# Token maximum spread by a broadcast turn, and new step orders in the middle and last turn of a vision-transformer block with soft mixture of experts

## The chip, the cores and the metric

The kernel runs on all 8 cores of one Trainium2 chip. 64 images are split into 8 per core; each core runs the same program and no core waits for another. The time is device microseconds of the slowest core. Three executions of the kernel before gave 479.2, 479.64 and 481.42 us, so the median is 479.64 us.

## The reference

```
h = patches @ W.T + b, class token in front, + positions; cls_tok in front     (64, 198, 192)
h = h + attn(layernorm(h))      12 heads of 16, causal, softmax over keys
x = layernorm(h)
logits = x . phi_n              (64, 198 tokens, 64 experts x 16 slots = 1024)
D = softmax(logits, over tokens)       C = softmax(logits, over the 1024 slots)
Xs = D.T x                      per expert and slot
Ys = gelu(LN_n(Xs) @ w1_n + b1_n) @ w2_n + b2_n
h = h + C Ys
```

All in float32. D's softmax subtracts the maximum of each slot over the tokens, C's the maximum of each token over the 1024 slots. That second one is what the change touches: the "token maximum".

## The kernel before, in words

An image has 198 tokens, kept as two halves of 99. The kernel has two stages. In the first, `all_turns` walks the images in turns (L1197): turn i holds the attention of image i (steps `a.*`), the embedding and q/k of image i+1 (`e.*`), and the routing (`m.*`) of image i-1. Turn -1 has only `e`, turn 0 `a` and `e`, turns 1 to 6 all three, and turn 7 (the last) `a` and `m`, and behind them the routing of image 7 as `z.*`. Each engine runs its own list of steps, written by hand: `PE_ORDER`, `ACT_ORDER`, `DVE_ORDER` (L968 to L975) for turns 1 to 6, and `PE_LAST`, `ACT_LAST`, `DVE_LAST` (L984 to L992) for turn 7. GpSimd's order stands in the code of `run_pool` (L1167). The lists of different engines meet only through semaphores. The second stage is a loop over 32 pairs of experts, and a last combination with C.

The steps that matter here, with the line of their main instruction:

- `a.s0`, `a.s1`, `a.s2`: scores of four heads each on PE (L491), masked by DVE (L669, L673) and reduced to minima (L679), then exponentials on ACT (L583). PE's next scores wait until DVE has masked the last ones (`S_masked`), since they share four PSUM banks. `a.s0` of turn i also waits for `h2_ready` of turn i-1, as bank 3 is shared with the projection.
- `a.p0` to `a.p2`: probabilities turned on PE (L505), copied by ACT (L592). `a.w0`, `a.w1`: weighed values (L526, L529); DVE's `a.weigh*` divides them (L693 to L706). `a.proj`: projection on PE (L541), residual on DVE (L715, sets `h2_ready`) and statistics.
- `e.norm1` on DVE (L628) gives xn1, which PE turns in `e.turn1` (L430); `e.q0` to `e.q2` (L457) follow, and DVE's `e.spread0`, `e.spread1` (L640, L644) set `qk_spread`. `e.k` on DVE (L653, L656) makes the parts of q and k.
- `m.l0`, `m.l2` on PE: logits (L766, L771), copied by ACT in four steps `m.l0` to `m.l3` (L847). DVE takes slot maxima in `m.slot0` to `m.slot2` (L901); `slot0` waits until two copies are made, the others until three and four. The slot maximum is subtracted by GpSimd for the first half of the slots (`pool_shift`, L1163, waits for `slot0`) and by DVE for the rest (`m.shift1`, `m.shift2`, L910). PE's `m.dturn` (L808) turns all this; it waits for GpSimd's half, DVE's half and `qk_spread`. ACT takes exponentials (L868).
- `m.x0` to `m.x3`: dispatch on PE (L834), reciprocal on DVE (L963), scaled copy on ACT (L890). `m.x2` waits for ACT's copy of `m.x0`, `m.x3` for that of `m.x1`. `n.x3` is `m.x3` of the turn before, done one turn later.
- Token maximum: DVE's `m.tokpart` (L937 to L943) reduces the slots of one partition, PE's `m.tokmax` (L785) turns the result, DVE's `m.tokmax` (L950) reduces it to one column of 99 for each half, and then makes two diagonal matrices of it (L954). PE's `m.spread` multiplies a matrix of ones by them (L794): in each of the 128 rows stand the 99 maxima. ACT copies them (`m.spread`, L854) and GpSimd subtracts them (`pool_combine`, L1151); ACT's `m.combine` takes exponentials (L860). For image 7 this is done in the expert loop, at p = 2 and p = 4.
- In `z.*` of the last turn the four quarters go one by one: DVE's `z.c0` to `z.c3` (L919, L923; `c1` waits until two copies are made, and so on), PE's `z.d0` to `z.d3` (L818), ACT's exponentials (L876), PE's `z.x*`. ACT's scaled copy of `z.x0` lets SyncE move the rows to `ein`; statistics, norm (L1373) and PE's first turn of the expert stage (L1288) follow, then `z.x3` and the first hidden products (L1306, L1319).

SyncE issues the moves of `xs`, the store of the shifted logits and the weight loads, in a program that the change leaves as it is.

## Time and profile before

| | |
|---|---|
| median of three executions | 479.64 us |
| the profiled execution | 478.74 us |
| its span (slowest core, core 1) | 476.9 us |
| PE busy | 456.3 us, 96% of the span |
| DVE busy | 336.3 us, 71% |
| ACT busy | 234.3 us, 49% |
| POOL busy | 94.6 us, 20% |
| a middle turn, embedding to embedding | 30.8 us, six of them |
| the cores' spans | 472.1 to 476.9 us |

The profiled execution is 1.8 us longer than its span, and 0.9 us under the median. The profile names instructions by the line of the kernel; PE is matmul and PEld its weight load, which overlap. Gaps are shown in brackets, with the instruction that ended them.

### The profile page before, as it was taken

Reading aid. Unit: us, or ns where it says so; the run is one execution under the profiler, and the core shown is the slowest. Engines: PE = TensorE matmul, PEld = TensorE weight load, DVE = VectorE, ACT = ScalarE, POOL = GpSimd, SP = SyncE. Lnnn points to the kernel's source line nnn. Section 1 sums busy time; section 2 is a strip of 40 time slices with the busy share of each in tenths; the row PEclk is TensorE's granted clock in tenths of the full one; section 3 lists DMA queues with packets and bytes.
Section 4 is the critical chain, followed back from the end, with each engine's and each line's share of the span. In section 5 each row is a group of like instructions: output and inputs, shape, how many; then the busy total and the mean of one; then the engine's idle time right before and its main releaser. Section 6 shows DMA issues by size and latency. Waiting matters only on the chain.

```text
span 476.9 us, 10110 instructions; the slowest of 8 cores (472.1 to 476.9 us)
## 1 busy us (share of the span) xinstructions
PE 456.3 (96%) x3914; PEld 421.9 (88%) x3914; DVE 336.3 (71%) x883; ACT 234.3 (49%) x584; POOL 94.6 (20%) x110
## 2 busy tenths in 40 slices
PE   8899999999999999999989979899999999999996
PEld 7798889888888898988968779799999999999996
DVE  3696989898889888888944648766587587435211
ACT  1364686667767767678682534343333333343000
POOL 1330115233152132510510041211102102000000
PEclk9999999999999999999988979999999999999999
DMA  8610002705414051120395429999999999941111
GB/s 207 211 48 2 1 1 78 208 18 147 124 48 140 1 142 46 35 102 1 112 272 167 151 64 303 346 300 278 316 314 299 335 320 271 260 109 48 29 41 33
DMA packets 20647, 70.69 MB, mean 148 GB/s; under 512 B 2456, under 2 KB 13576, under 8 KB 16376
## 3 DMA queue, kind: packets, MB, share of 16 engines
q1 hardware_dynamic: 19352, 68.83, 48.0%
q10 hardware_dynamic: 1248, 1.22, 1.0%
q8 instruction: 31, 0.51, 0.4%
q14 instruction: 16, 0.13, 0.1%
HBM read 51.34 MB, written 6.08 MB: 120 GB/s over the span
## 4 chain that ended last, share of the span: by engine, by line
PE 80%; DVE 11%; ACT 3%; issue 3%; DMA 2%; SPq 0%; POOL 0%; DVEq 0%; ACTq 0%
PE ps L1338 12%; PE ps L1306 10%; PE ps L1432 9%; PE ps L834 9%; PE ps L417 5%; PE ps L1319 5%; PE ps L505 4%; PE ps L541 4%; PE ps L457 3%; PE ps L808 3%; PE ps L766 3%; DVE xn L628 2%; PE ps L1288 2%; PE ps L526 2%; DMA posb<-in_pos 2%
## 5 line engine op out<-in xcount | busy, mean ns | idle before, releaser
L1350 ACT ACTIVATE hid<-ps,b1T 128x128 f32<-128x128 f32 x192 | 53.0, 375 | 85.8 <-PE ps L1338 47.5
L583 ACT ACTIVATE S<-S,mn 99x99 f32<-99x99 f32 x192 | 61.8, 408 | 8.9 <-DVE mn L679 8.9
L1338 PE MATMUL ps<-wbuf,hid 128*128 128x192 f32 x384 | 65.2, 326 | 0.0
L1338 PEld LDWEIGHTS ps<-wbuf,hid 128*128 128x128 f32 x384 | 62.0, 190 | 0.2 <-ACT hid L1350 0.2
L1387 DVE TENSOR_SCALAR xs<-ps,gT,bT 128x128 f32<-128x128 f32 x96 | 32.1, 403 | 37.0 <-PE ps L1288 37.0
L1151 POOL TENSOR_TENSOR Td<-LT,tok_bc 128x396 f32<-128x396 f32 x32 | 36.0, 1153 | 80.6 <-ACT tok_bc L854 80.6
L1306 PE MATMUL ps<-xs,wbuf 128*128 128x128 f32 x384 | 51.0, 284 | 0.0
L834 PE MATMUL ps<-xn,E 99*128 99x193 f32 x256 | 49.0, 336 | 0.3 <-ACT E L868 0.2
L1306 PEld LDWEIGHTS ps<-xs,wbuf 128*128 128x128 f32 x384 | 47.4, 196 | 2.0
L834 PEld LDWEIGHTS ps<-xn,E 99*128 99x128 f32 x256 | 43.0, 194 | 1.6 <-ACT E L868 1.2
L890 ACT ACTIVATE xs<-ps,rz 128x192 f32<-128x192 f32 x64 | 23.3, 415 | 31.9 <-DVE rz L963 31.9
L679 DVE TENSOR_REDUCE mn<-S 99x4 f32<-99x396 f32 (+1 forms) x48 | 34.8, 768 | 0.8
L505 PE MATMUL ps<-ident,S 99*99 99x99 f32 x288 | 30.1, 254 | 2.1 <-ACT PT L592 1.8
L592 ACT ACTIVATE PT<-ps 99x1188 f32<-99x1188 f32 x24 | 27.8, 1160 | 7.3 <-PE ps L505 7.3
L505 PEld LDWEIGHTS ps<-ident,S 99*99 99x99 f32 x288 | 27.3, 168 | 4.4 <-issue 2.8
L417 PE MATMUL ps<-wbuf 128*99 128x192 f32 x168 | 28.9, 329 | 0.0
L417 PEld LDWEIGHTS ps<-wbuf 128*99 128x99 f32 x168 | 26.8, 166 | 0.6
L1398 DVE COPY ys<-ps 128x384 f32<-128x384 f32 x32 | 17.9, 559 | 13.1 <-PE ps L1338 13.1
L1319 PE MATMUL ps<-xs,wbuf 64*128 64x128 f32 x384 | 26.0, 281 | 0.4 <-DVE xs L1387 0.4
L766 PE MATMUL ps<-xn2T,phiT 128*128 128x198 f32 x128 | 25.1, 338 | 1.4 <-ACT xn2T L550 0.7
L1319 PEld LDWEIGHTS ps<-xs,wbuf 64*128 64x128 f32 x384 | 22.8, 187 | 2.6 <-issue 0.8
L1421 POOL TENSOR_TENSOR eve<-emv,eps_ln 128x8 f32<-128x8 f32 (+1 forms) x9 | 4.8, 530 | 99.9 <-DVE emv L1367 99.9
(131 smaller groups left out, 835.8 us busy)
## 6 DMA issues: line engine op xcount, KB each, us to landing
wbuf<-in_w SPq DMA_DIRECT2D x32, 1152.0 KB, 10.5
ein<-xs SPq DMA_DIRECT2D x32, 192.0 KB, 2.6
combine_scratch<-Td SPq DMA_DIRECT2D x6, 792.0 KB, 6.4
ein<-ys SPq DMA_DIRECT2D x24, 193.0 KB, 10.5
wbuf<-in_xT SPq DMA_DIRECT2D x7, 594.0 KB, 8.4
wbuf<-combine_scratch SPq DMA_DIRECT2D x4, 792.0 KB, 13.7
LT<-combine_scratch SPq DMA_DIRECT2D x2, 792.0 KB, 13.0
cys<-ys SPq DMA_DIRECT2D x8, 193.0 KB, 8.9
```

Source lines behind the costliest of these rows:

```text
L417: mm = pe.matmul(ps[0:TT, embed_bank(i), t * EMB:(t + 1) * EMB], xT[i % 2][:, k, t * TT:(t + 1) * TT], WT[:, k, :], start=(k == 0), stop=( ...
L505: mm = pe.transpose(ps[0:TT, c, g * TT:(g + 1) * TT], S[:, HG * j + g, c * TT:(c + 1) * TT], ident[0:TT, 0:TT])
L583: p = act.activation(s, s, ACT.Exp, bias=mn[:, t, n:n + 1], scale=-1.0)
L679: m = dve.tensor_reduce(mn[:, t, HG * j:HG * (j + 1)], s[:, :, t * TT:(2 * t + 1) * TT], AX.X, ALU.min)
L766: pe.matmul(ps[:, logits_bank(i, k + b), u * TOK:(u + 1) * TOK], phiT[:, b, 2 * (k + b) + u, :], xn2T[:, b, :], start=(u == 0), stop=False)
L834: mm = pe.matmul(ps[:, 6 + k % 2, (j % 2) * (EMB + 1):(j % 2 + 1) * (EMB + 1)], E[0:TT, t, j * 128:(j + 1) * 128], xn2(i)[:, t, :], start= ...
L1151: u_ = pool.tensor_tensor(Td(i)[:, j:j + 2, :], LT(i)[:, j:j + 2, :], tok_bc[:, :].unsqueeze(1).broadcast_to([128, 2, TOK]), ALU.subtract)
L1306: mm = pe.matmul(ps[:, hidden_bank(p, u), m * 128:(m + 1) * 128], w[:, 2 * u, m * 128:(m + 1) * 128], x[:, 2 * u, :], start=(first and m = ...
L1319: mm = pe.matmul(ps[:, hidden_bank(p, u), m * 128:(m + 1) * 128], w[half, 1, m * 128:(m + 1) * 128], x[half, 1, :], start=(first and m == ...
L1338: mm = pe.matmul(ps[:, out_bank(p), u * EMB:(u + 1) * EMB], hid[p % 2][:, u, c, :], ew2[p % NW][:, u, c, :], start=(c == 0), stop=(c == HC ...
L1350: g = act.activation(hid[p % 2][:, u, m, :], ps[:, hidden_bank(p, u), m * 128:(m + 1) * 128], ACT.Gelu, bias=b1T[:, m, 2 * p + u:2 * p + u ...
L1432: mm = pe.matmul(ps[0:TT, combine_bank(n) + t, 0:YW], CT_all[i][:, j, t * TT:(t + 1) * TT], cys[j // 2][:, i, j % 2, :], start=(j == 0), s ...
```

## The change

The diff, cut to its core. `ones`, `tok_diag` and `tdiag_ready` go. The spread on PE turns one column of `tok_max`, read 128 times, against the identity, where it was a product of ones and a diagonal. DVE's `m.tokmax` ends with the reduction. The six lists get new orders, and GpSimd's order is written as a list, which is the order that it had.

```diff
-            pool.memset(ones[:, :], 1.0).then_inc(pool_set, 1)
-            pool.wait_ge(pool_set, 5)
+            pool.wait_ge(pool_set, 4)
...
             def tokmax_spread(pe, i):
-                pe.wait_ge(tdiag_ready, i + 1)
+                pe.wait_ge(tmax_ready, i + 1)
                 for t in range(2):
-                    mm = pe.matmul(ps[:, tokmax_bank(i), 256 + t * TT:256 + (t + 1) * TT], ones[:, :], tok_diag[:, t, :],
-                                   start=True, stop=True)
+                    mm = pe.transpose(ps[:, tokmax_bank(i), 256 + t * TT:256 + (t + 1) * TT],
+                                      tok_max[:, t:t + 1].broadcast_to([TT, 128]), ident[0:TT, 0:TT])
                 mm.then_inc(tbc_ready, 1)
...
             def tokmax(dve, i):
                 dve.wait_ge(tpartT_ready, i + 1)
+                wait_past(dve, tbc_ready, i)
                 dve.tensor_reduce(tok_max[:, :], ps[0:TT, tokmax_bank(i), 0:256].rearrange("p (t n) -> p t n", t=2), AX.X,
                                   ALU.max).then_inc(tmax_ready, 1)
-                dve.wait_ge(tmax_ready, i + 1)
-                for t in range(2):
-                    d = dve.tensor_scalar(tok_diag[:, t, :], ident[0:TT, 0:TT], tok_max[:, t:t + 1], None,
-                                          ALU.mult)
-                d.then_inc(tdiag_ready, 1)
...
-        PE_ORDER = ["a.s0", "a.v", "n.x3", "a.s1", "e.embed0", "e.embed1", "m.turn2", "a.s2", "m.l0", "a.p0", "m.l2",
+        PE_ORDER = ["n.x3", "a.s0", "a.v", "a.s1", "e.embed0", "e.embed1", "m.turn2", "a.s2", "m.l0", "a.p0", "m.l2",
                     "e.turn1", "a.p1", "e.q0", "e.q1", "e.q2", "a.w0", "m.dturn", "a.p2", "m.tokmax", "m.x0", "a.w1",
-                    "m.spread", "m.x1", "a.proj", "m.x2"]
-        ACT_ORDER = ["a.s0", "m.turn2", "a.s1", "m.l1", "m.l0", "a.p0", "m.l2", "m.l3", "e.turn1", "a.p1", "a.s2",
+                    "m.spread", "m.x1", "m.x2", "a.proj"]
+        ACT_ORDER = ["a.s0", "m.turn2", "a.s1", "m.l0", "a.p0", "m.l1", "m.l2", "m.l3", "e.turn1", "a.p1", "a.s2",
                      "m.dturn", "a.p2", "e.qk", "m.spread", "m.x0", "m.x1", "m.combine", "m.x2", "e.v", "m.x3"]
-        DVE_ORDER = ["a.s0", "n.x3", "m.norm2", "a.s1", "e.embed", "a.s2", "m.slot0", "e.norm1", "m.slot1", "m.slot2",
-                     "m.shift1", "m.shift2", "e.spread0", "e.spread1", "m.tokpart", "a.weigh0", "m.tokmax",
-                     "a.weigh1", "m.x0", "e.k", "m.x1", "a.proj", "m.x2"]
+        DVE_ORDER = ["a.s0", "n.x3", "m.norm2", "a.s1", "e.embed", "a.s2", "e.norm1", "m.slot0", "m.slot1", "m.slot2",
+                     "m.shift1", "m.shift2", "e.spread0", "e.spread1", "m.tokpart", "a.weigh0", "m.x0", "m.tokmax",
+                     "a.weigh1", "m.x1", "e.k", "m.x2", "a.proj"]
+        POOL_ORDER = ["e.rstd", "m.shift0", "m.combine", "e.hb", "a.rstd"]
...
         PE_LAST = ["a.s0", "a.v", "n.x3", "a.s1", "m.turn2", "a.s2", "m.l0", "a.p0", "m.l2", "a.p1", "a.p2", "a.w0",
                    "m.dturn", "a.w1", "m.x0", "a.proj", "m.x1", "m.x2", "m.x3", "z.turn2", "z.l0", "z.l2", "z.d0",
-                   "m.tokmax", "z.d1", "z.x0", "z.d2", "m.spread", "z.d3", "z.x1", "z.x2"]
-        ACT_LAST = ["a.s0", "m.turn2", "a.s1", "m.l1", "m.l0", "a.p0", "a.s2", "m.l2", "a.p1", "m.l3", "a.p2",
-                    "m.dturn", "m.x0", "m.x1", "m.x2", "z.turn2", "m.x3", "z.l0", "z.l1", "z.d0", "z.l2", "z.d1",
-                    "z.l3", "z.x0", "m.spread", "z.d2", "z.d3", "z.x1", "z.x2", "z.x3"]
-        DVE_LAST = ["a.s0", "n.x3", "m.norm2", "a.s1", "a.s2", "m.slot0", "m.slot1", "m.slot2", "m.shift2",
-                    "m.shift1", "a.weigh0", "a.weigh1", "m.x0", "a.proj", "m.x1", "z.norm2", "m.x2", "m.x3",
-                    "m.tokpart", "z.c0", "z.c1", "m.tokmax", "z.c2", "z.x0", "z.c3", "z.x1"]
+                   "m.tokmax", "z.x0", "z.d1", "m.spread", "z.x1", "z.d2", "z.x2", "z.d3"]
+        ACT_LAST = ["a.s0", "m.turn2", "a.s1", "m.l0", "m.l1", "a.p0", "a.s2", "a.p1", "m.l2", "m.l3", "a.p2",
+                    "m.dturn", "m.x0", "m.x1", "m.x2", "z.turn2", "m.x3", "z.l0", "z.d0", "z.l3", "z.l2", "z.x0",
+                    "m.spread", "z.l1", "z.d1", "z.d2", "z.x1", "z.d3", "z.x2", "z.x3"]
+        DVE_LAST = ["a.s0", "n.x3", "m.norm2", "a.s1", "a.s2", "m.slot0", "m.slot1", "m.slot2", "m.shift1",
+                    "m.shift2", "a.weigh0", "a.weigh1", "m.tokpart", "m.x0", "a.proj", "m.x1", "m.x2", "z.norm2",
+                    "m.x3", "z.c0", "z.c1", "z.x0", "m.tokmax", "z.c2", "z.c3", "z.x1"]
```

`z.c1` waits for a count of two copies. In ACT's new list the second copy made is that of the last quarter (`z.l3`), and its own quarter is copied later (`z.l1`): from `z.l3` on, `z.c1` may start.

## Rows read from the trace of the kernel before

**Rows 1.** Spans of the cores: two of the eight.
```profile
core 1: 476.9 us, clock 0.985
...
core 6: 472.5 us, clock 0.996
```

**Rows 2.** Timeline of a middle turn, PE, core 1: start us, us, instructions, gap before.
```profile
107.61 0.30 PE L491 MATMUL ps<-k_high,qT 32*99 32x100 f32 x4
...
109.53 1.47 PE L834 MATMUL ps<-xn,E 99*128 99x193 f32 x8
...
115.46 0.51 PE L440 MATMUL ps<-ident,xn 99*128 99x99 f32 x4
...
121.62 0.94 PE L771 MATMUL ps<-xn2T,phiT 64*128 64x198 f32 x8
122.89 0.54 PE L430 MATMUL ps<-ident,xn 99*96 99x99 f32 x4 [0.34 <-DVE xn L628]
...
127.75 1.96 PE L808 MATMUL ps<-ident,Td 128*99 128x128 f32 x16
...
133.07 0.69 PE L794 MATMUL ps<-tok_diag,ones 99*128 99x99 f32 x4
133.60 1.50 PE L834 MATMUL ps<-xn,E 99*128 99x193 f32 x8
...
137.00 1.48 PE L834 MATMUL ps<-xn,E 99*128 99x193 f32 x8
```

**Rows 3.** Timeline of the same turn, DVE, core 1.
```profile
108.76 0.97 DVE L673 SCALAR_TENSOR_TENSOR S<-ps,mask 99x792 f32<-99x792 f32 x1
...
111.21 0.65 DVE L726 TENSOR_SCALAR xn<-h_all,mv,rs 99x192 f32<-99x192 f32 x2
...
120.99 1.85 DVE L628 TENSOR_SCALAR xn<-h,mv,rs 99x192 f32<-99x192 f32 x2
...
124.07 1.04 DVE L910 TENSOR_TENSOR Td<-LT,slot_max 128x396 f32<-128x396 f32 x2
...
127.20 0.40 DVE L644 STREAM_SHUFFLE qk_twice<-ps 128x198 f32<-128x198 f32 x1
...
137.25 0.53 DVE L715 TENSOR_TENSOR h_all<-ps,hb 99x384 f32<-99x384 f32 x1
```

**Rows 4.** Timeline of the same turn, POOL, core 1.
```profile
121.15 1.57 POOL L1163 TENSOR_TENSOR Td<-LT,slot_max 128x792 f32<-128x792 f32 x1 [2.94 <-DVE slot_max L901]
```

**Rows 5.** Timeline of the last turn, ACT and DVE, core 1.
```profile
245.41 0.48 ACT L847 ACTIVATE LT<-ps 128x396 f32<-128x396 f32 x1
245.79 1.14 ACT L592 ACTIVATE PT<-ps 99x1188 f32<-99x1188 f32 x1
...
247.96 1.05 DVE L910 TENSOR_TENSOR Td<-LT,slot_max 128x396 f32<-128x396 f32 x2
```

**Rows 6.** Timeline of the last turn, PE, cores 0 (first two rows) and 1.
```profile
246.95 1.26 PE L505 MATMUL ps<-ident,S 99*99 99x99 f32 x12 [1.77 <-ACT PT L592]
...
252.49 1.58 PE L834 MATMUL ps<-xn,E 99*128 99x193 f32 x8 [0.57 <-ACT E L868]
...
247.08 1.45 PE L505 MATMUL ps<-ident,S 99*99 99x99 f32 x12 [1.77 <-ACT PT L592]
...
255.45 1.58 PE L834 MATMUL ps<-xn,E 99*128 99x193 f32 x8 [0.22 <-ACT E L868]
```

**Rows 7.** Timeline into the expert stage, PE, cores 6 (first two rows) and 1.
```profile
277.98 0.52 PE L1288 MATMUL ps<-ident,ein 128*128 128x128 f32 x3 [2.79 <-DVE ein L1373]
...
281.67 0.94 PE L1319 MATMUL ps<-xs,wbuf 64*128 64x128 f32 x12
...
273.84 2.79 PE L834 MATMUL ps<-xn,E 99*128 99x193 f32 x16
279.39 0.87 PE L1288 MATMUL ps<-ident,ein 128*128 128x128 f32 x3 [2.76 <-DVE ein L1373]
...
285.79 0.94 PE L1319 MATMUL ps<-xs,wbuf 64*128 64x128 f32 x12
```

More of the change, by code:

```diff
@@ L106, in vit_tower @@
         ein = [sb(f"ein{g}", [128, GX * YW]) for g in range(QUARTERS)]
-        ones = sb("ones", [TT, 128])
         xs = sb("xs", [128, SJ, EMB])
@@ L113, in vit_tower @@
         tok_bc = sb("tok_bc", [128, TOK])
-        tok_diag = sb("tok_diag", [TT, 2, TT])
         phase_a = ExitStack()
@@ L347, in vit_tower @@
         tmax_ready = sem("tmax_ready")
-        tdiag_ready = sem("tdiag_ready")
         tbc_ready = sem("tbc_ready")
@@ L1165, in pool_shift, with run_pool @@
                                ALU.subtract).then_inc(Td_first_ready, 1)
-        def run_pool(pool, i, parts):
-            if "e" in parts:
-                pool_rstd(pool, i + 1, mv1, ve1, rs1, mv1_ready, ve1_ready, rs1_ready, xn1_ready)
-            if "m" in parts:
-                pool_shift(pool, i - 1)
-                if i < LAST:
-                    pool_combine(pool, i - 1)
-            if "e" in parts:
-                if i == -1:
-                    pool.wait_ge(bproj_loaded, 16)
-                wait_past(pool, h2_ready, i + 1)
-                pool.tensor_tensor(hb[:, :, :], h[:, :, :],
-                                   bproj[0:TT, :].unsqueeze(1).broadcast_to([TT, 2, EMB]),
-                                   ALU.add).then_inc(hb_ready, 1)
-            if "a" in parts:
-                pool_rstd(pool, i, mv2, ve2, rs2, mv2_ready, ve2_ready, rs2_ready, xn2_ready)
+        def run_pool(pool, i, parts, order=POOL_ORDER):
+            for s in order:
+                if s[0] not in parts:
+                    continue
+                if s == "e.rstd":
+                    pool_rstd(pool, i + 1, mv1, ve1, rs1, mv1_ready, ve1_ready, rs1_ready, xn1_ready)
+                elif s == "m.shift0":
+                    pool_shift(pool, i - 1)
+                elif s == "m.combine":
+                    if i < LAST:
+                        pool_combine(pool, i - 1)
+                elif s == "e.hb":
+                    if i == -1:
+                        pool.wait_ge(bproj_loaded, 16)
+                    wait_past(pool, h2_ready, i + 1)
+                    pool.tensor_tensor(hb[:, :, :], h[:, :, :],
+                                       bproj[0:TT, :].unsqueeze(1).broadcast_to([TT, 2, EMB]),
+                                       ALU.add).then_inc(hb_ready, 1)
+                elif s == "a.rstd":
+                    pool_rstd(pool, i, mv2, ve2, rs2, mv2_ready, ve2_ready, rs2_ready, xn2_ready)
         def load_combine(sp, i):
```

## The prediction

> **What bounds the kernel now.** The table of busy shares comes first: PE is busy in 96% of the span and no other engine in over 71%. So a step order pays only by removing one of PE's short gaps, or work that PE does itself. The spans of the cores come second. All run one program, yet core 1 takes 476.9 us and core 6 takes 472.5 [rows 1]; the time is that of the worst core. Third, the timeline of a middle turn shows where PE stands still. There are six such turns, 30.8 us each, and they repeat to a few hundredths. Only one gap is large: PE waits 0.34 us for xn1 ahead of `e.turn1` [rows 2]. The reader is to see in DVE's rows why xn1 is late: the two norm instructions take 1.85 us there, while the same pair of 99x192 operations on the other layer norm takes 0.65 [rows 3]. GpSimd's subtraction runs from 121.15 to 122.72 [rows 4] and the pair ends at 122.84. It is held up by that subtraction.
>
> Fourth, the last turn. PE idles 1.77 us ahead of its third turn of probabilities [rows 6], and 2.76 us ahead of the first turn of the expert stage [rows 7]. Behind each gap some cores do the same work more slowly. From `a.p2` to the first dispatch core 0 takes 252.49 - 246.95 = 5.54 us, core 1 takes 255.45 - 247.08 = 8.37 [rows 6]. From L1288 to the first L1319 core 6 takes 3.69 us and core 1 takes 6.40 [rows 7]. The program is one and the same: the granted clock of these stretches lay at its lower level (1.2 GHz) for a part of the time on core 1, at the upper one (2.4 GHz) on the better core. That costs core 1 2.83 + 2.71 = 5.5 us, which is more than its 4.4 us to core 6, as core 6 lost a part at the first place itself.
>
> **Part 1, the norm ahead of slot 0 (middle turns).** `e.norm1` now runs before `m.slot0`, which releases GpSimd's subtraction. It should take 0.65 us instead of 1.85 and be done over a microsecond before `m.l2` ends on PE. The gap goes: PE starts `e.turn1` behind L771 (121.62 + 0.94 = 122.56) instead of at 122.89. I take -0.35 a turn, from 0.3 to 0.4 by the same rows. Next in line is ACT's copy of xn1T, which stands behind two copies of logits; it then ends about when `a.p1` does, so a few hundredths at most come back.
>
> **Part 2, the spread.** Four instructions on PE take 133.60 - 133.07 = 0.53 us until the next step starts. Turns of 99x99 are one instruction each, and four of them take 0.51 [rows 2], drain included, so two cost some 0.2. I take -0.3 a turn; the ends are 0 (a column read 128 times loads more slowly, which no row shows) and -0.45. DVE loses 0.45 us of diagonals, which is needed: `m.tokmax` now stands behind `m.x0`, so that the maximum is ready just as `a.w1` ends. Its semaphore wait on the spread before is long met.
>
> **Part 3, x3 and the projection.** In steady turns `n.x3` now covers what `m.x2` covered, the residual that `a.s0` waits for. But between `a.s0` and `a.s1` only `a.v` is left. The masks end at 108.76 + 0.97 = 109.73, while `a.v` is over at 109.53, where x3 started. PE then waits 0.05 + 0.20 = 0.25 us. That is +0.25 for turns 2 to 6; turn 1 had no x3 and had this wait already. `m.x2` ahead of the projection needs ACT's copy of `m.x0`. That copy comes earlier, since DVE now does the reciprocal of `m.x0` ahead of `a.weigh1`; I cost it at 0, and its reserve is about 0.2 us. DVE's `e.k` shares its time with GpSimd's combine as before, and ends over a microsecond before `a.s0`.
>
> **Part 4, into the last turn.** `PE_LAST` still begins with `a.s0`, and nothing stands between it and the projection any more. Residual and handover are bare: PE would start at 137.78, the end of L715, and not at 137.00, so +0.8.
>
> **Part 5, ACT's copies.** In the middle turns `m.l1` goes behind `a.p0`, so `m.slot0` starts some 0.7 us later on DVE, and GpSimd's subtraction with it. It then runs beside `m.slot1`, `m.slot2` and the start of `m.shift1`, where it used to run beside the norm. DVE has that much idle time ahead of `e.spread0`, but all of it is used up. The reserve of `m.dturn` is thin as well: `qk_spread` comes at 127.60, PE starts at 127.75 [rows 2, 3]. I take 0, with 0 to +0.3 a turn. In the last turn `a.p1` goes ahead of `m.l2`: PE's gap of 1.77 shrinks by 245.79 - 245.41 = 0.38. Behind it the shifts on DVE are late next: they end at 249.01 [rows 5], will end about 0.1 later, and `m.dturn` on a core at the upper clock was ready just then. Of 0.38 about 0.2 stays.
>
> **Part 6, the last quarters.** The path into the expert stage goes through `z.x0`, its scaled copy, the move and the statistics. Neither the first quarter's turn nor its exponential moves, so `z.x0` starts as before. DVE's reciprocal of `z.x1` now falls right ahead of the statistics: +0.2 for that, within -0.2 and +0.5. `z.c1` is released by the copy of another quarter, later than before but still ahead of its turn on PE. What changes is where PE idles: `z.x1` and `z.x2` ran without a gap from 273.84 [rows 7] and then came 2.76 us of nothing. Now each waits for its own exponentials, and `z.d3` follows, so that I expect holes of about 1.4, 0.7 and 0.9. The spread of image 7 in the expert loop saves 0.3. GpSimd's list and the missing memset of `ones` cost nothing; at the start PE waits for DMAs.
>
> **The sum.** Middle turns: 6 x (-0.35 - 0.3) + 5 x 0.25 = -2.65. Into the last turn +0.8. ACT's order -0.2, last quarters +0.2, last spread -0.3. Together -2.15, say -2.2 us. That leaves the clock. Both of its losses follow holes that this change cuts up. The losses at the second place come in steps, 0 on core 6 and 2.71 on core 1; half of that is 1.35, which I take as what the worst core gets back. With it the sum is -3.6, from 478.74 to 475.1 for the profiled execution, and from the median 479.64 to 476.0.
>
> A rule is weighed at part 5. The trace shows DVE held by GpSimd for the norm [rows 3, 4]. The Trainium skill (SBUF — State Buffer, "SBUF: two separate sides") says that DVE and GpSimd share a port pair under an exclusive lock, taken by DVE only in a two-port mode or with two SBUF inputs; by it the slot reductions pass freely and only the shifts are held, until the subtraction ends.
>
> A second one bears on part 6. The trace has PE's turns (L808) at full speed in the middle turns. The same skill (TensorE: Matmul & The Clock Gate, "Part 4: PE-mode transpose") says that turns do not count as busy for the clock in the way that products do; by it the turns laid into the holes would give back nothing, and the result would be that of rival 1.
>
> **Rival 1: the orders save, the clock gives nothing back.** For it: at the first place the same hole of 1.77 us cost core 0 nothing and core 1 2.83, so the loss hangs little on the program. The worst of eight cores picks the bad case. Against it: the hole of 2.76 becomes three. It gives 479.64 - 2.2 = 477.4.
>
> **Rival 2: thin margins eat half.** ACT's xn1T copy, the spread of q and k, the copy of `m.x0` and the maximum all end within 0.2 us of PE's need. If they cost 0.2 a turn together, 1.2 us return: 478.6 without the clock.
>
> **Rival 3, slower: GpSimd's subtraction holds the slot reductions.** No row has L901 beside it. If it holds them as it held the norm, `m.slot1` starts 1.3 us later, `e.spread0` about 1.0, and `m.dturn` with it: +6.0 in six turns, -2.2 + 6.0 = +3.8, 483.4 us. It turns the sign from 0.4 us a turn on. Against it: L679, a reduction too, keeps its time beside GpSimd's short operations.
>
> **Rival 4: the clock stays up at both places.** The worst core then saves up to the 4.4 us between cores 1 and 6: 479.64 - 2.2 - 4.4 = 473.0.
>
> **How the numbers follow.** Forecast 0.42, rival 1 0.27, rival 2 0.14, rival 3 0.07, rival 4 0.10. A measurement of this kernel can tell about 0.5%, 2.4 us, so faster begins below 477.2. The forecast and rival 4 lie below, rival 1 stands on the line and gives 0.09: 0.61 faster. Rival 3 is the 0.07 slower, and 0.32 stays for no change. The range runs from rival 4 to a little above rival 2, 473.0 to 479.4. The bounds of parts 1 and 2 (0.05 + 0.3 a turn, 2.1 us in six) fit into it.
>
> **What would show it.** L628 at 0.37 us an instruction and no wait of L430 for it; a middle turn of 30.4 us or, where `e.turn1` and the spread give all, 30.3; a wait of L491 for L673 of 0.25 in turns 2 to 6; 0.8 ahead of the last turn's first scores; L901 unchanged beside L1163; two turns of about 0.1 us in the spread's place; the hole ahead of L1288 below 1.5 us, and fewer cores at a lower clock there. Wrong would be: turns of 30.8 or longer, `m.dturn` waiting for L644 by more than now, or a new hole that takes the clock down.

## The result, and the profile after

The changed kernel takes 477.46 us, median of 20 runs, against 479.62 us of 20 runs of the kernel before on the same chip. The ratio is 0.9953, with a 95% interval of 0.9934 to 0.9972: 2.2 us, 0.5% faster. Medians here are over all runs; the ratios leave out those in which a die was slowed, here two of the 20 (496.1 and 551.5 us). That the kernel is faster is clear of the noise. The size lies just inside the 2.4 us that the prediction took as its bound: by its own line of 477.2 the result counts as no change.

The profiled execution took 477.26 us. The list of spans (span and mean granted clock of each core) shows what the median hides:

```profile
core 1: 467.9 us, clock 1.000
...
core 7: 475.5 us, clock 0.992
```

The best cores gained over 4 us on the best of before (472.1), the worst only 1.4 on core 1 [rows 1]. So the reading goes by stages. Each length below is the difference of two starts on PE: the first embedding products of turns 1 and 6, the third turn of probabilities in the last turn, its first dispatch, the first turn of the expert stage, the first half products behind it (L1319 before, L1317 after), and the first product of the last combination. The first rows of both columns hold the start-up, which differs between executions (49.7 to 55.4 us over all the cores seen) for reasons that no run here was made for.

| stage, us | before, core 0 | before, core 1 (slowest) | after, core 1 | after, core 7 (slowest) |
|---|---|---|---|---|
| to the embedding in turn 1 | 49.79 | 49.94 | 50.24 | 50.40 |
| five middle turns | 153.93 | 153.92 | 151.20 | 151.21 |
| to the third turn of probabilities | 43.23 | 43.22 | 42.91 | 42.92 |
| to the first dispatch (**first place**) | 5.54 | 8.37 | 5.55 | 7.07 |
| to the expert stage | 23.71 | 23.94 | 24.01 | 24.03 |
| to the half products (**second place**) | 5.08 | 6.40 | 3.68 | 3.69 |
| expert loop, to the last combination | 145.29 | 145.31 | 144.50 | 150.31 |

Read down, a core that nothing disturbs saves 2.7 in the five turns, 0.3 behind them, 1.4 or 2.7 at the second place and 0.8 in the expert loop, and pays 0.3 in the last quarters. Core 7 had all of this too, and lost 5.8 us in the expert loop, where before only one core had lost anything (0.7). Core 5, not in the table, kept the clock at both places and lost 1.3 us between them (25.33 us to the expert stage instead of 24.01), behind a hole that the change made; its trace is shown with the last turn below.

**A middle turn.** It takes 30.24 us, where it took 30.79. The timeline of PE, core 7:

```profile
108.64 1.55 PE L464 MATMUL ps<-wv,xn1T 97*99 97x192 f32 x8
110.27 0.30 PE L487 MATMUL ps<-k_high,qT 32*99 32x100 f32 x4
...
120.97 0.94 PE L767 MATMUL ps<-xn2T,phiT 64*128 64x198 f32 x8
121.85 0.55 PE L426 MATMUL ps<-ident,xn 99*96 99x99 f32 x4
...
126.78 1.96 PE L805 MATMUL ps<-ident,Td 128*99 128x128 f32 x16
...
132.13 0.38 PE L791 MATMUL ps<-ident,tok_max 99*128 99x99 f32 x2
132.35 2.81 PE L831 MATMUL ps<-xn,E 99*128 99x193 f32 x16
135.00 2.11 PE L537 MATMUL ps<-wproj,onT 128*99 128x192 f32 x12
136.94 1.48 PE L831 MATMUL ps<-xn,E 99*128 99x193 f32 x8
```

The turn of xn1 (L426) follows the logits with no wait in brackets. The spread (L791) is two instructions, and the next step starts 132.35 - 132.13 = 0.22 us later, against 0.53 [rows 2]. The products of `m.x1` and `m.x2` now run as one group of 16, in 2.65 us. The timeline of DVE, core 7:

```profile
109.25 0.97 DVE L669 SCALAR_TENSOR_TENSOR S<-ps,mask 99x792 f32<-99x792 f32 x1
...
119.35 0.66 DVE L624 TENSOR_SCALAR xn<-h,mv,rs 99x192 f32<-99x192 f32 x2
121.30 0.98 DVE L898 TENSOR_REDUCE slot_max<-LT 128x4 f32<-128x792 f32 x1 [1.28 <-ACT LT L844]
122.48 1.04 DVE L898 TENSOR_REDUCE slot_max<-LT 128x2 f32<-128x396 f32 x2 [0.20 <-ACT LT L844]
123.43 1.33 DVE L907 TENSOR_TENSOR Td<-LT,slot_max 128x396 f32<-128x396 f32 x2
...
133.97 1.50 DVE L649 SCALAR_TENSOR_TENSOR qT<-qk_twice,parity,q_high 128x594 fp32r<-128x594 f32 x1
135.39 1.53 DVE L652 TENSOR_TENSOR k_rest<-qk_twice,k_high 128x594 fp32r<-128x594 f32 x1
```

and of GpSimd (POOL), same core:

```profile
122.35 1.51 POOL L1157 TENSOR_TENSOR Td<-LT,slot_max 128x792 f32<-128x792 f32 x1 [4.70 <-DVE slot_max L898]
132.96 4.77 POOL L1145 TENSOR_TENSOR Td<-LT,tok_bc 128x396 f32<-128x396 f32 x4 [9.10 <-ACT tok_bc L851]
```

The norm takes 0.66 where it took 1.85 [rows 3]. The reductions at 122.48 lie inside GpSimd's subtraction (to 123.86) and keep their 1.04. The shifts behind them take 1.33 instead of 1.04: they are held for the 0.4 us in which they overlap it. The masks end at 110.22 and PE's next scores start at 110.27.

**The last turn**, PE, core 7:

```profile
228.60 0.29 PE L487 MATMUL ps<-k_high,qT 32*99 32x100 f32 x4 [0.74 <-DVE h_all L711]
...
244.53 1.26 PE L501 MATMUL ps<-ident,S 99*99 99x99 f32 x12 [1.39 <-ACT PT L588]
...
247.37 3.12 PE L805 MATMUL ps<-ident,Td 128*99 128x128 f32 x16
...
270.18 1.58 PE L831 MATMUL ps<-xn,E 99*128 99x193 f32 x8 [1.30 <-ACT E L873]
...
272.88 1.58 PE L831 MATMUL ps<-xn,E 99*128 99x193 f32 x8 [0.69 <-ACT E L873]
...
275.63 0.52 PE L1286 MATMUL ps<-ident,ein 128*128 128x128 f32 x3 [0.73 <-ACT E L873]
```

The first scores of the last turn wait 0.74 us for the residual. The hole ahead of the third turn of probabilities is 1.39, was 1.77 [rows 6]. On this core the clock still fell behind it: 16 turns take 3.12 us, and 1.96 on core 1. The hole of 2.76 ahead of the expert stage [rows 7] has become 1.30, 0.69 and 0.73. The first of these still takes the clock down on some cores. On core 5 the dispatch behind it takes 2.89 us, where it takes 1.58 on core 7:

```profile
268.83 2.89 PE L831 MATMUL ps<-xn,E 99*128 99x193 f32 x8 [1.30 <-ACT E L873]
```

From 270 to 272 us the granted clock of that core is 0.50, the lower level (1.2 GHz).

**The expert loop**, PE, core 7, where most of the 5.8 us went:

```profile
391.84 2.12 PE L1336 MATMUL ps<-wbuf,hid 128*128 128x192 f32 x12
395.36 2.19 PE L1336 MATMUL ps<-wbuf,hid 128*128 128x192 f32 x12 [1.41 <-DVE ys L1396]
399.64 2.67 PE L1304 MATMUL ps<-xs,wbuf 128*128 128x128 f32 x12 [2.09 <-issue]
402.24 2.10 PE L1317 MATMUL ps<-xs,wbuf 64*128 64x128 f32 x24
```

The first wait is for DVE's copy of the outputs. The groups of instructions from 290 to 430 us say what DVE waits for: the moves of the outputs out of the buffer that it writes next.

```profile
L1396 DVE COPY ys<-ps 128x384 f32<-128x384 f32 x31 | 17.3, 557 | 30.3 <-DMA ein<-ys 21.2 <-PE ps L1336 9.1
```

The page's table of DMA issues (KB each, median us from issue to landing) has these moves of 193 KB at 16.2 us, and at 10.5 in the kernel before. The profile names no releaser for the second wait. Its products are the first of a pair of experts and need that pair's weights, and those loads take 15.1 us where they took 10.5, so a late load is the likely cause:

```profile
wbuf<-in_w SPq DMA_DIRECT2D x32, 1152.0 KB, 15.1
...
ein<-ys SPq DMA_DIRECT2D x24, 193.0 KB, 16.2
```

The busy times by stretch show the rest (us, then busy time of PE, PEld, DVE, ACT and POOL, granted clock, share of the DMA engines, GB/s):

```profile
388.00:396.00 8.00, 6.56 (x59) 5.94 (x59) 3.06 (x10) 3.32 (x12) 0.00 (x0) 1.00 1.04 274
396.00:400.00 4.00, 1.91 (x13) 1.64 (x12) 3.96 (x17) 0.00 (x0) 2.90 (x2) 0.99 1.00 279
400.00:404.00 4.00, 4.00 (x33) 3.77 (x34) 2.12 (x7) 0.27 (x2) 0.35 (x1) 0.59 1.02 279
```

The DMA engines are full. PE stood still for 1.41 + 2.09 = 3.5 us, and behind it the granted clock is 0.59 from 400 to 404 us, a part at the lower of the two levels (1.2 GHz): 24 products of L1317 take 2.10 and not 1.61. That, and the slower start at 399.64, is most of the other 2.3 us.

### The profile page after: what moved, and what is told of

Read it like the earlier page. It is cut to its first block, busy times and chain, and to the rows that moved or that the text cites. A ratio compares the mean times of both kernels' runs of the same rounds, so it can differ in the third digit from the quotient of the medians.

```text
span 475.5 us, 10068 instructions; the slowest of 8 cores (467.9 to 475.5 us)
## 1 busy us (share of the span) xinstructions
PE 452.8 (95%) x3898; PEld 418.5 (88%) x3898; DVE 331.3 (70%) x867; ACT 233.8 (49%) x584; POOL 94.9 (20%) x109
## 4 chain that ended last, share of the span: by engine, by line
PE 70%; DMA 14%; DVE 9%; ACT 3%; issue 2%; SPq 0%; POOL 0%; DVEq 0%; ACTq 0%
DMA ein<-ys 13%; PE ps L831 9%; PE ps L1430 9%; PE ps L1336 7%; PE ps L1304 5%; PE ps L501 5%; PE ps L413 5%; PE ps L762 5%; PE ps L453 3%; PE ps L537 3%; PE ps L1317 3%; PE ps L805 3%; PE ps L767 3%; PE ps L522 2%; DVE S L669 2%; DMA posb<-in_pos 2%
## 5 line engine op out<-in xcount | busy, mean ns | idle before, releaser
L831 PE MATMUL ps<-xn,E 99*128 99x193 f32 x256 | 47.1, 331 | 2.9 <-ACT E L873 2.5
L831 PEld LDWEIGHTS ps<-xn,E 99*128 99x128 f32 x256 | 41.6, 190 | 4.8 <-ACT E L873 3.1
L1317 PE MATMUL ps<-xs,wbuf 64*128 64x128 f32 x384 | 26.5, 284 | 0.4 <-DVE xs L1385 0.4
L1317 PEld LDWEIGHTS ps<-xs,wbuf 64*128 64x128 f32 x384 | 23.3, 191 | 2.7 <-issue 1.0
## 6 DMA issues: line engine op xcount, KB each, us to landing
wbuf<-in_w SPq DMA_DIRECT2D x32, 1152.0 KB, 15.1
ein<-ys SPq DMA_DIRECT2D x24, 193.0 KB, 16.2
```

What stands on the lines that cost most here:

```text
L831: mm = pe.matmul(ps[:, 6 + k % 2, (j % 2) * (EMB + 1):(j % 2 + 1) * (EMB + 1)], E[0:TT, t, j * 128:(j + 1) * 128], xn2(i)[:, t, :], start= ...
L1317: mm = pe.matmul(ps[:, hidden_bank(p, u), m * 128:(m + 1) * 128], w[half, 1, m * 128:(m + 1) * 128], x[half, 1, :], start=(first and m == ...
```

## The experiments

Two theories came out of the two traces. **A:** the change did what it says, its orders save some 3.5 us and the clock at the second place is kept because the hole is cut up; what is missing was taken by the transfers of the expert loop. **B:** the slow cores are slow by the clock, as before, and the waits in the loop are a product of one execution.

### The middle turns: one part at a time

`norm_only` is the kernel before with one exchange:

```diff
-        DVE_ORDER = [... "a.s2", "m.slot0", "e.norm1", "m.slot1", ...
+        DVE_ORDER = [... "a.s2", "e.norm1", "m.slot0", "m.slot1", ...
```

> The kernel before with e.norm1 ahead of m.slot0 in DVE's middle list, and nothing else changed. Theory (GpSimd's subtraction held the norm): L628 takes 0.37 us an instruction in all middle turns, PE's wait of 0.34 for it goes, a middle turn falls from 30.78 to 30.4 us. Rival (PE's next wait, ACT's copy of xn1T, takes its place): 30.6 or more. Rival (GpSimd's subtraction now holds the slot maxima L901): L901 above 0.57 and the turn at 31 or more.

The five turns took 152.28 us, 30.46 each: -0.33 a turn. This one exchange gives 1.65 of the 2.73 us that the whole change saves in the five turns. The time was 477.83 us, one run. Its PE timeline has `122.16` for the turn of xn1, with no wait, right behind the logits; DVE, core 1:

```profile
119.57 0.66 DVE L628 TENSOR_SCALAR xn<-h,mv,rs 99x192 f32<-99x192 f32 x2
120.15 0.97 DVE L901 TENSOR_REDUCE slot_max<-LT 128x4 f32<-128x792 f32 x1
```

`spread_only` is the kernel before with the new spread (PE turns the broadcast column, DVE makes no diagonals, with its wait for the last spread) and the old orders:

```diff
-                    mm = pe.matmul(ps[...], ones[:, :], tok_diag[:, t, :], start=True, stop=True)
+                    mm = pe.transpose(ps[...], tok_max[:, t:t + 1].broadcast_to([TT, 128]), ident[0:TT, 0:TT])
```

> The kernel before with the broadcast turn as spread, all orders as before. Theory (0.3 us of PE's own time a turn): a middle turn of 30.5 us. Rival (the projection behind it waits for DVE's division anyway, so that the time saved ahead of it becomes a wait): 30.75, with a wait of PE for onT of about 0.3.

The five turns took 154.60 us, 30.92 each: 0.13 a turn *slower*. The expert loop, where the same spread stands once, took 144.50 us on undisturbed cores where it took 145.30. The time was 480.71 us, one run. The middle turn on PE, core 1:

```profile
133.89 0.38 PE L794 MATMUL ps<-ident,tok_max 99*128 99x99 f32 x2
134.11 1.50 PE L834 MATMUL ps<-xn,E 99*128 99x193 f32 x8
135.78 2.19 PE L541 MATMUL ps<-wproj,onT 128*99 128x192 f32 x12 [0.17 <-DVE onT L706]
```

and on DVE, core 1:

```profile
135.72 1.51 DVE L653 SCALAR_TENSOR_TENSOR qT<-qk_twice,parity,q_high 128x594 fp32r<-128x594 f32 x1
137.16 1.52 DVE L656 TENSOR_TENSOR k_rest<-qk_twice,k_high 128x594 fp32r<-128x594 f32 x1
138.61 0.16 DVE L959 RECIPROCAL rz<-ps 128x2 f32<-128x2 f32 x1
138.69 0.53 DVE L715 TENSOR_TENSOR h_all<-ps,hb 99x384 f32<-99x384 f32 x1
```

The spread itself saves its 0.31 (134.11 - 133.89 = 0.22 us, where it was 0.53). Two things take it back. The projection now comes sooner than DVE's values: from the dispatch to the projection it is 135.78 - 134.11 = 1.67 us, where it is 1.37 in the kernel before (0.17 of it in brackets). That costs 0.30, and it is the rival named ahead of the run. And GpSimd's combine starts sooner against DVE's list, so that `e.k`'s first instruction takes 1.51 us. In the kernel before (DVE, core 1) it took 0.90:

```profile
134.91 0.90 DVE L653 SCALAR_TENSOR_TENSOR qT<-qk_twice,parity,q_high 128x594 fp32r<-128x594 f32 x1
```

The residual (L715) ends at 139.22 and the next turn's scores (L491) start at 139.36. From the start of `m.x2` that is 1.55 us, where the kernel before has 1.41: another 0.14. Together -0.31 + 0.30 + 0.14 = +0.13.

`after_oldspread` is the changed kernel with the old spread and its diagonals.

> The kernel after with the old spread (ones times a diagonal, made by DVE behind m.tokmax). Theory (the new orders need the broadcast turn, since m.tokmax now stands behind m.x0, and the diagonals come on top of it): a middle turn of 30.9 us, with a wait of PE for tok_diag of 0.3 or more, so that the whole gain of the middle turns is gone; and 145.3 us from the first product of the expert stage to the combination. Rival (the two parts simply add): 30.25 + 0.3 = 30.55 us.

The five turns took 155.11 us, 31.02 each: the same 0.31 us of work is worth 0.78 a turn under the new orders. PE, core 1:

```profile
135.10 0.69 PE L795 MATMUL ps<-tok_diag,ones 99*128 99x99 f32 x4 [0.43 <-DVE tok_diag L955]
```

In the new order the maximum stands behind `m.x0`, and the diagonals come 0.43 us late; 0.43 + 0.31 is the difference but for 0.04. The last turn's quarters lost the same way (24.80 instead of 24.01). The time was 483.37 us, one run. So the spread and the full set of orders belong together: neither is worth having alone, though the single exchange of `norm_only` is.

### The last turn and the clock

The stage lengths of every profiled execution (us; floor means the length on cores that wait for nothing; the last two columns count the cores over the floor by more than 0.5 and the most that one lost):

| kernel | five turns | first place at 5.5 | to the expert stage | second place under 3.75 | loop, floor | cores over it | most |
|---|---|---|---|---|---|---|---|
| before | 153.93 | 4 of 8 | 23.7 | 1 of 8 | 145.30 | 1 | 0.7 |
| norm_only | 152.28 | 3 | 23.7 | 1 | 145.30 | 1 | 3.6 |
| spread_only | 154.60 | 2 | 23.7 | 1 | 144.50 | 3 | 4.0 |
| before_half | 153.93 | 2 | 23.7 | 2 | 145.30 | 0 | 0.0 |
| before_fill | 153.93 | 3 | 24.8 | 8 | 145.30 | 2 | 2.6 |
| after | 151.20 | 6 | 24.0 | 8 | 144.50 | 6 | 5.8 |
| after_oldlast | 151.21 | 7 | 23.7 | 0 | 144.50 | 3 | 4.0 |
| after_oldspread | 155.11 | 5 | 24.8 | 8 | 145.30 | 3 | 3.2 |
| after_own | 151.20 | 6 | 24.0 | 6 | 144.50 | 5 | 5.2 |
| after_half | 151.20 | 5 | 24.0 | 8 | 144.50 | 0 | 0.0 |
| after_late | 151.20 | 5 | 24.0 | 6 | 144.50 | 2 | 1.0 |
| after_fill | 151.20 | 8 | 24.7 | 8 | 144.50 | 6 | 6.4 |
| after_late_fill | 151.20 | 8 | 24.7 | 8 | 144.50 | 7 | 6.4 |
| after_half_fill | 151.20 | 8 | 24.7 | 8 | 144.50 | 0 | 0.0 |

`after_oldlast` is the changed kernel with the three lists of the last turn as they were.

> The kernel after with the three lists of the last turn as before. Theory (the order of the last quarters is what keeps PE's clock at its upper level into the expert stage, by cutting the hole ahead of L1286): that hole is 2.7 us again, and from L1286 to the first L1317 most cores take 5.1 or 6.4 us where the kernel after takes 3.7 on all; the turns stay at 30.25. Rival (that the eight cores all kept the clock there was chance): 3.7 on most cores here too.

All eight cores took 5.07 us or more at the second place again, as in nearly all executions that have the old lists and no fill: 35 of 40 cores. With the new lists and no fill 36 of 40 cores took under 3.75, the other four 4.03 to 4.07; with idle products (below) it was 24 of 24. But on six of those 40 cores the clock fell earlier, behind the new hole of 1.30: they take 25.3 to 26.0 us to the expert stage instead of 24.0 (one in `after`, one in `after_half`, two each in `after_own` and `after_late`). PE, core 0:

```profile
274.98 0.52 PE L1286 MATMUL ps<-ident,ein 128*128 128x128 f32 x3 [2.79 <-DVE ein L1371]
275.33 2.23 PE L831 MATMUL ps<-xn,E 99*128 99x193 f32 x8
277.36 2.44 PE L1304 MATMUL ps<-xs,wbuf 128*128 128x128 f32 x12
```

The hole of 2.79 is back, and the products behind it take 2.23 and 2.44 where they take 1.48 and 1.58 on cores that kept the upper clock. The profiled execution took 476.34 us.

`before_fill` fills that hole in the kernel before, and changes nothing else:

```diff
+                keep_busy(pe, 4, 18)
                 pe.wait_ge(E_last_ready, 2)
                 pe_expert.turn(pe, 0)
```

> The kernel before with 18 idle products (ident by ident, 128 columns) laid into the hole of 2.8 us ahead of the first turn of the expert stage. If the standing still of PE in that hole takes the clock down, the stretch from that turn to the first hidden products falls from 5.1 us or more on seven cores to 3.7 on nearly all, and the time falls by 1.4 to 2.7 us on cores that had no loss of their own later. If the loss hangs on what came before (the lists of the last turn), the stretch stays at 5.1 or more. The stretch from the third turn of probabilities to the first dispatch stays as it was, between 5.5 and 8.7.

The second place took 3.66 us on all eight cores. The timeline of PE, core 6:

```profile
278.08 4.18 PE L390 MATMUL ps<-ident 128*128 128x128 f32 x36
282.10 0.49 PE L1288 MATMUL ps<-ident,ein 128*128 128x128 f32 x3
```

So the standing still in the hole is the cause. The idle products were 1.1 us too many for the hole (24.77 instead of 23.7 to the expert stage), which returned most of the 1.4: 480.0 us, one run. The fall of 1.4 to 2.7 us that was expected of the time did not come.

`after_own` exchanges the two copies that the new list of ACT has in an odd order. In the change `z.c1` starts when `z.l3` is copied and works on what its quarter of `LT` held before, the logits of image 5; here it waits for its own. The timeline of the changed kernel, core 1, has the slot maximum of `z.c1` (DVE) ahead of the copy of its logits (ACT):

```profile
264.96 0.57 DVE L916 TENSOR_REDUCE slot_max<-LT 128x2 f32<-128x396 f32 x1 [2.35 <-ACT LT L844]
...
267.42 0.49 ACT L844 ACTIVATE LT<-ps 128x396 f32<-128x396 f32 x1
```

So the changed kernel has a fault: for image 7 the weights with which a quarter of the slots gather their tokens come from the logits of image 5. No run here measured how far that moves the output.

```diff
-        ACT_LAST = [... "z.d0", "z.l3", "z.l2", "z.x0", "m.spread", "z.l1", "z.d1", ...
+        ACT_LAST = [... "z.d0", "z.l1", "z.l2", "z.x0", "m.spread", "z.l3", "z.d1", ...
```

> The kernel after with z.l1 and z.l3 exchanged in ACT's last list, so that z.c1 waits for the copy of its own quarter (in the kernel after it works on what LT held before). Both are one copy of the same size. Theory: no stage length changes by over 0.05 us on a core at the upper clock (5.54 from a.p2 to the first dispatch, 24.0 from there to L1286, 3.7 to L1317, 144.5 or more from there to the combination). Rival (the odd order is worth time): 24.3 or more from the first dispatch to L1286.

All stages stand as in the changed kernel. The odd order buys nothing, so the fault can be mended at no cost that these stages show. On two cores the clock fell behind the hole of 1.30 (25.94 and 26.04 to the expert stage), as it did on core 5 of the changed kernel. The time was 479.24 us, one run.

### The transfers of the expert loop

`after_half` and `before_half` load only the first of the two weight matrices for pairs 10 to 31 and use what the buffer held for the other. Their output is therefore wrong; everything else is computed as it was:

```diff
-            eng.dma_start(wbuf[p % NW][:, 0:2 * WIDE], w12_in[p]).then_inc(w_loaded[p % NW], 16)
+            cols = 2 * WIDE if p < NW else WIDE
+            eng.dma_start(wbuf[p % NW][:, 0:cols], w12_in[p, :, 0:cols]).then_inc(w_loaded[p % NW], 16)
```

> The kernel after, with only the first half of each weight load for pairs 10 to 31: the second products of these pairs use the weights of earlier pairs, which leaves out 13 MB of loads and changes these products. Theory (in the changed kernel the transfers of the expert stage are the bound on the slowest core): all cores take 144.5 us from the first product of the expert stage to the combination, no wait for weights or for moves of ys is left, and the time falls to about 472 us (467.9 to 471 for a core by its clock, and 1.8). Rival (the clock alone sets the slowest core): stage lengths as they were, time within 1.5 us of 477.5.

> The kernel before with the same half loads for pairs 10 to 31 (the second products of these pairs use earlier weights). Theory (before the change PE was still the slower of the two in the expert stage, and the losses of clock set the slowest core): 478 to 479.5 us, within 0.3% of the kernel before. Against after_half the whole change is then worth 6 to 7 us. Rival (the transfers bound both kernels alike): it gains as much as after_half does, some 5 us.

With half the loads the changed kernel took 473.75 us (4 runs), ratio to the kernel before 0.9898 (0.987 to 0.9926). The kernel before took 478.54 (10 runs), 0.9975 (0.9945 to 1.0005). All eight cores of `after_half` take 144.50 us in the loop, and the moves of 193 KB land in 5.4 us. Core 7, 290 to 430 us:

```profile
290.00:430.00 140.00, 138.60 (x1172) 134.58 (x1171) 91.82 (x275) 52.70 (x178) 17.51 (x16) 1.00 0.65 187
```

Both were run on one chip. With the transfers out of the way the change is worth 478.54 - 473.75 = 4.8 us, or 3.7 by the two ratios; where they are not it is worth 2.2. That is theory A: between 1.5 and 2.6 us of the gain go back to the transfers, on four runs against ten. Two expectations were missed, as the time was to be about 472 and the change worth 6 to 7.

`after_late` puts the first two loads of the last combination, 792 KB each, behind the last weight loads, in the hope that the waits around 390 us go. It has the order of `after_own` too.

```diff
-                        load_combine(sp, 0)
-                        load_combine(sp, 1)
...
+                        if p == PAIRS - NW:
+                            load_combine(sp, 0)
+                            load_combine(sp, 1)
                         load_combine(sp, p - (PAIRS - NW) + 2)
```

> after_own with the loads of the combine logits of images 0 and 1 (1.6 MB) issued at pair 22, behind the last weight load, where the kernel after issues them at pair 16. Nothing is left out. Theory (these transfers stand ahead of the weight loads in a stage in which the transfers are the bound): the waits of PE ahead of the combination on the slow cores shrink, 144.5 to 146.5 us from the first product to the combination where the kernel after has up to 150.3, and a time of about 474 us. Rival (the total of the transfers counts, not their order): lengths up to 150 us and a time within 1 us of 477.5; or the combination then waits for its own loads, over 42 us long.

The profiled execution looked like a cure (1.0 us at most in the loop), though up to 1.1 us moved into the last combination, which now waits for its loads. The median did not: 477.91 us (10 runs), ratio 0.9939 (0.9904 to 0.9973), which is the changed kernel's within the intervals.

### Clock and transfers together

`after_fill` is `after_own` with idle products in three holes, `after_late_fill` the same with the late loads, `after_half_fill` the same as `after_fill` with half the weight loads.

```diff
+                if (i, s) == (LAST, "a.p2"):
+                    keep_busy(pe, 5, 9)
+                if (i, s) == (B, "m.x1"):
+                    keep_busy(pe, 5, 9)
...
+                keep_busy(pe, 5, 5)
                 pe.wait_ge(E_last_ready, 2)
```

> The changed kernel with the copies of the fourth and second quarter exchanged back, and with idle products in three places: nine in the hole of 1.39 us ahead of the third turn of probabilities, nine ahead of the second dispatch of image 7, five ahead of the first turn of the expert stage. Theory (holes take the clock down, and the transfers of the expert stage set the rest): the first site takes 5.5 us on all cores and the last turn's rest 24.0, but the expert stage stays as uneven as in the changed kernel (144.5 to 150), so that the time is 476 to 478. Rival (the clock is what makes the slow cores slow): 473 to 474.5.

> The same idle products, and the first two loads of the last combination put behind the last weight loads instead of ahead of them, as in the run with the late loads. Theory: the first site takes 5.5 us on all cores, the rest of the last turn 24.0, the expert stage 144.5 to 145.5, so the slowest core has no loss left but its start: 472 to 475 us, 1.0 to 1.5% under the kernel before. Rival (idle products do not hold the clock, or delay the real work as much as they give back): 477 to 479, as the late loads alone.

> The changed kernel with the idle products of the run before and with half of each weight load left out for pairs 10 to 31, so both suspected causes are taken away at once. If clock and transfers are all that separates the slow cores from the fast ones, every core has 5.5 us at the first site, 3.7 at the second and 144.5 from the hidden products to the last combination; the spans differ by the start alone (under 2.5 us) and the median is 471 to 473 us, 0.7 under twice the stretch of the idle products but 1 to 2.5 below half the loads alone (473.75). If a third cause exists, spans still differ by 4 us or more and the time stays at 474 or above.

The fills do all that was asked of them: 5.5 us at the first place and 3.66 at the second on 24 of 24 cores. They cost 0.5 ahead of the first place and 0.7 in the quarters. PE of `after_fill`, core 7:

```profile
243.55 2.20 PE L386 MATMUL ps<-ident 128*128 128x128 f32 x18
245.58 1.21 PE L501 MATMUL ps<-ident,S 99*99 99x99 f32 x12
...
247.88 1.99 PE L805 MATMUL ps<-ident,Td 128*99 128x128 f32 x16
```

And the time stays: 477.69 us (10 runs, ratio 0.9925, 0.989 to 0.996) and 478.06 (12 runs, 0.9928, 0.9892 to 0.9964). In the loop cores lose up to 6.4 us now, with the late loads too, and with these one core loses another 4.1 in the last combination (49.7 us where it takes 45.5): that expectation of 144.5 to 145.5 was plainly wrong, and the quiet loop of `after_late` was chance. Theory B falls. With the loads halved as well, every core has the same length in every stage and the time is 473.43 us (4 runs, ratio 0.9842, 0.9759 to 0.9926), with spans of 469.0 to 472.8 that differ by the start. The expected 471 to 473 was missed by a little: the fills gave no more than 0.3 over the loads alone.

No kernel that does the whole work is shown to be faster than the changed one.

**What the lost time goes with.** Not with which core comes late. Over the 44 pairs of neighbouring cores (0 and 1, 2 and 3, and so on) in the eleven executions with full loads, the two together lose in the loop 4.5 us on average where they reach the half products within 0.5 us of each other, 2.5 to 3.0 where 0.5 to 2 apart, 1.6 where 2 to 3, and 0.4 where more than 3 (7 pairs). Over the executions, the wider the eight cores are spread, the less they lose: 4.5 us of spread and 0.1 lost per core before, 1.7 and 2.7 after, 0.7 and 3.4 in `after_late_fill` (correlation -0.74). It is not a matter of neighbours alone: the same cores paired in other ways (0 and 2, 0 and 3, 0 and 4, 0 and 5, and so on) show the same slope more weakly, with correlations of -0.19 to -0.40 where neighbours have -0.51. That is an observation on few executions; no run moved one core against another, so it is argued and not shown. The Trainium skill (HBM Reference, "Specifications (TRN2)") has two cores share the bandwidth of one memory, which would make neighbours in step slow each other; no run here shows which cores share. The rows have 274 to 279 GB/s on a core whose DMA engines are full.

## Why the prediction was right, and where it was not

The forecast was 476.0 us, a saving of 3.6; it was 2.2. The range holds the result. The chance of 0.61 lay on faster, below 477.2, and 477.46 misses that line by a little. The number is that of rival 1 (477.4), and its cause is not: rival 1 said that the clock gives nothing back, and at the second place it gave back the whole loss.

**Part 1, right.** `norm_only` measured -0.33 a turn, forecast -0.35. PE reaches L426 0.41 sooner (11.01 us from the embedding, 11.42 before), and 0.07 of that is lost behind it (4.93 us from L426 to L805, 4.86 before). That ACT's copy of xn1T, next in line, is the cause is not shown: the first product of `e.q0` comes 1.43 us after L426 in both kernels.

**Part 2, right in its price, wrong as a part that stands alone.** The two turns take 0.22 us from start to start, forecast some 0.2. But "-0.3 a turn" held only with the new order around it: +0.13 without. The step missed was what an earlier spread sets off. In the old order the projection then waits for DVE's values (0.30), and `e.k`, which part 3 had "as before", is held by GpSimd's combine, 1.50 us where the kernel before has 0.90 (0.14 at the next scores). In the changed kernel `m.x2` stands ahead of the projection, and both waits are gone though `e.k` takes its 1.50. In the expert loop the diagonals stood on PE's path (a wait of 0.64 ahead of L794, 0.15 ahead of L791 now), and the spread is worth 0.8 there, not 0.3.

**Part 3, right, and one term short.** PE's wait ahead of `a.s1` is 0.24 (from L464 to L487 1.63 us, 1.39 where it does not wait), forecast 0.25. Not forecast: from the first product behind the spread to the end of the projection and `m.x2` it is 4.59 us instead of 4.81, as PE no longer goes to and fro between dispatch and projection. With -0.37 from `a.s1` to L426, +0.07, +0.03 up to the spread, -0.31, -0.22 and +0.24 the turn is 0.56 shorter by single starts and 0.55 by the five turns; forecast 0.40.

**Parts 4 and 5, right in kind, 0.25 short in size.** From the embedding of turn 6 to the third turn of probabilities the forecast has -0.65 + 0.8 - 0.2 = -0.05, and -0.30 was measured. The bare residual costs 0.74 us of waiting (0.8 forecast). ACT's order gives its whole 0.38 (43.30 us with the old lists in `after_oldlast`, 42.92 with the new), not 0.2. The rest is the shorter turn. The middle copies cost nothing, and rival 3 falls: the reductions keep 1.04 us beside GpSimd's subtraction, and only the shifts are held, by 0.3. The rule of the Trainium skill that the prediction weighed there (SBUF — State Buffer, "SBUF: two separate sides") says the same of both, and the trace agrees: 1.04 and 1.33 us.

**Part 6, right in its lengths.** Holes of 1.30, 0.69 and 0.73 (forecast 1.4, 0.7, 0.9), and +0.30 to the expert stage (forecast +0.2). But the prediction named "a new hole that takes the clock down" as a sign of being wrong, and the hole of 1.30 did so on six of 40 cores, among them core 5 of the changed kernel, at 1.3 to 2.0 us each. It had no term for that.

**The sum without the clock** is -2.7 - 0.3 + 0.3 - 0.8 = -3.5 against the forecast -2.2.

**The clock.** Forecast: half of 2.71 back on the worst core. Shown: the loss at the second place is gone on all eight cores of the changed kernel (`after_oldlast` brings it back, `before_fill` takes it away by itself). With turns and products alternating where the hole was, the clock stayed up there, but for the six cores on which it fell behind the first of the new holes. The Trainium skill's rule on turns (TensorE: Matmul & The Clock Gate, "Part 4: PE-mode transpose") would have made this rival 1; the trace does not bear that out for the two together, 3.68 us on all eight cores, and turns alone were not tried. At the first place the losses became fewer: 27 of 48 cores behind the hole of 1.77 without a fill, 13 of 40 behind the one of 1.39. That the shorter hole is the reason is not shown: `after_oldlast` has the new middle turns and the old hole of 1.77, and lost the clock on one core of eight, where the executions with the old middle turns lost it on 26 of 40.

**The step that failed is the last one of the sum:** that what a core gains up to the expert stage reaches the end. -3.5 and -1.4 to -2.7 make 4.9 to 6.2 us, and the slowest core returned up to 5.8 in the expert loop. The prediction looked at that loop for PE's waits, found next to none, and never asked for its DMA share: it was 0.99 to 1.02 on all eight cores from 290 to 410 us in the kernel before too. That the forecast came within 1.5 us is luck: the gain was forecast too small (3.6 instead of 4.9 to 6.2 us) and the loss in the loop not at all, and the two errors have opposite signs.

## What to carry to other kernels

Look at the DMA share of the stages *behind* a change before counting its gain. A stage at 1.0 with no waits is not free: here halving the loads brought all eight cores back to 144.50 us. That eight cores which arrive closer together push it over its edge is a guess that fits, not shown. Cost a step by what its earlier end sets off on other engines, not by its length: the same 0.31 us of work was worth -0.13 us a turn in the old order and 0.78 in the new. And where the time is that of the slowest of eight cores, compare stage lengths over all cores; one core's total, or one execution, says little (`after_late`). A semaphore that counts copies does not say which copy was made: whoever reorders the copies has to check what each count stands for (`after_own`).

## What the hardware did that was not expected

- The same hole takes the granted clock down on some cores and not on others. Behind 2.8 us of standing still it fell on 35 of 40 cores, behind 1.77 on 27 of 48, behind 1.39 on 13 of 40, behind 1.30 on 6 of 40; with idle products in the last hole it stayed up on 32 of 32. Waits of 1.4 and 2.1 us in the expert loop of core 7 did the same: granted clock 0.59 for 4 us behind them.
- GpSimd beside DVE: of DVE's instructions the subtraction of the slot maximum (1.04 to 1.33 us for a pair), the first instruction of `e.k` with its two large inputs (0.90 or 1.50) and the norm's scale and shift (0.65 to 1.85 for a pair) are held. The slot reductions are not: a pair takes 1.04 us inside GpSimd's subtraction and 1.04 outside it.
- Moves of 193 KB among loads of 1152 KB land in 10.5 or in 16.2 us, in 5.4 with the loads halved.
